# Table rows gathered two and three stages later, target rows all in earlier, and blank matmuls inside a row chain of a graph network kernel

## The chip, the core and the metric

The kernel runs on one NeuronCore of a Trainium2 chip. It has five engines, each with an instruction queue of its own: TensorE (PE, the matmuls; its weight loads are a row of their own, PEld), VectorE (DVE), ScalarE (ACT), GpSimd (POOL) and SyncE (SP, which issues transfers). ACT and POOL issue transfers as well, and the indirect ones, where a column of indices says which rows are read or written, are all issued by POOL. Engines wait for each other by semaphores. The metric is the device time of one launch in microseconds, the median of three runs.

## The reference, cut to what matters

Five columns come in: node rows `x` (50000 x 64), `src` and `dst` (25000 edges, sorted by `dst`), edge attributes and edge weights. Four layers stand in a row, each with a layer norm and a relu ahead of it and added to `x` behind it:

```python
edge_index = jnp.stack([src, dst])
h = jnp.maximum(_layernorm(x, axis=-1), 0.0)
x = x + _L0_gnn_ref(h, edge_index)          # deviation of the messages at each target
h = jnp.maximum(_layernorm(x, axis=-1), 0.0)
x = x + _L1_gnn_ref(h, edge_index, edge_attr_64, ...)   # attention with 5 heads, two dense layers
h = jnp.maximum(_layernorm(x, axis=-1), 0.0)
x = x + _L2_gnn_ref(h, src, dst, edge_weight, 50000)    # rows src += weight * h[dst]
h = jnp.maximum(_layernorm(x, axis=-1), 0.0)
x = x + _L3_gnn_ref(h, src, dst, L3_gnn_W, L3_gnn_b)    # graph convolution, normed by both degrees
```

The first layer is, for each target node, the standard deviation over its messages `x[src]`; nodes that are no target get zero. The second ends in `_layernorm(x + h)`, with `h = (x @ fc_w + fc_b) @ fc1_w + fc1_b`.

## The kernel before

The edges are 200 tiles of 128 (NT), worked on in 25 chunks of 8 tiles (NCH, G). A tile has one edge on each of the 128 partitions. Since `dst` is sorted, a sum over the edges of a target is a matmul with a 0/1 matrix that VectorE makes by comparing a broadcast row of targets with a column of targets (L1031), and what crosses a tile border is carried by small stages of their own.

The program is a row of stages, each in a block that ends only when all five engines and the transfers that they wait for are done. In time order, and with what bears on the change:

- `tables` (L484): two one-hot matmuls for each tile make a table RT in memory. It has two numbers for each node: where its rows stand as a target, and how often it is a source. POOL gathers the first 112 of the 200 tiles of source rows XS here (L480).
- `dense` (L811): the layers on the node rows themselves, in 50 turns of VectorE, ScalarE and TensorE. Beside it, in its own queue, POOL gathers 200 tiles of table rows RO (two numbers for each edge, indexed by `src`), the other 88 tiles of XS and 56 tiles of target rows XD, in this order, and then waits for them all.
- a block of VectorE alone (L1113 to L1134): 12 dependent operations make from RO the index columns riI and gI and the degree column OD (`after_gather`), and a memset writes a column of ones into M.
- `first_messages` (l0a) with 72 gathers of XD, `carries`, and `means_and_squares` (l0c, the squares) with the last 72 of them. None of these reads RO, riI, gI or OD.
- `update` (l0e, the deviation stage, L1205): for each chunk VectorE makes the 0/1 matrix, scales the sums, waits for ScalarE's square root and adds to XD; then 8 operations (L1265) find for each edge whether its source comes again in the same or the next tile. They write a throw-away tile `hit` [P, 8, 256] and one column each of `lastR`. After the last chunk a chain of 18 small operations makes idY from them and from gI. POOL does two iotas here and is otherwise idle.
- the attention stages, which read riI first (L1619), and then `tails_and_sums` (l1g and l2a, the joined stage, L2018).

The joined stage runs in turns over the chunks (`turns_of_edges`), four chunks deep. In one turn TensorE's queue holds, in this order: three blank matmuls of 512 columns that keep it running (`keep`, L612), transposes of two tiles (L700), rows 0 and 1 of a chain, the 8 matmuls of the second layer (L717, into `pz`), rows 2 and 3, one blank, the 8 matmuls of the first (L728, into `py`), rows 4 and 5, the 16 matmuls of the next chunk's sums (L2195), and rows 6 and 7. A row of the chain is two float32 matmuls: one of this tile's messages with the 0/1 matrix of sources (L2205), and one that adds the row carried from the tile before (L2208). The second needs the copy of the row before, which ScalarE makes (L2170). POOL sends each row to memory with an adding indirect write (L2155). ScalarE's queue has the same order, with the root of the next message norm at its end (L2180), which VectorE waits for at the head of its next turn (L2112). Blanks write to the tile `pn`, which the transposes fill and ScalarE copies before the matmuls into `pz` may start.

Where the parts of the chain stand is set by hand, by calls of `between(part)` in `tail_pe` and `tail_act`, and part n is tiles 2n and 2n + 1:

```python
                            for j in range(2 * part, 2 * part + 2):
                                eng.matmul(pS[:, j % 2, 0:D], S2[:, u, j, :], m[:, u, j, :], start=True, stop=False)
```

Of the kernel before, what the change touches and what calls it, by code (L numbers as in the profile page):

```python
# [10 lines left out]
def gnn_program(nc, x, src, dst, edge_attr, edge_weight, Wl, bl, Wr, br, We, att, conv_bias,  # L11
# [15 lines left out]
    N, D = x.shape  # L27
# [125 lines left out]
    with top:  # L153
# [63 lines left out]
        RI = sb_in(early, "RI", [P, NT])  # L217
        gF = sb_in(early, "gF", [P, NT])
# [255 lines left out]
        XS_EARLY, XS_DENSE = 112, 88  # L474
        XD_DENSE, XD_FIRST = 56, 128
# [219 lines left out]
        def tail_pe(pe, q, w, k, flags, first, p=P, opened=False, between=lambda part: None):  # L695
# [13 lines left out]
            between(0)  # L709
# [10 lines left out]
            between(1)  # L720
# [10 lines left out]
            between(2)  # L731

        def tail_act(act, q, w, k, flags, p=P, between=lambda part: None):
# [23 lines left out]
            between(0)  # L757
# [3 lines left out]
            between(1)  # L761
# [3 lines left out]
            between(2)  # L765
# [45 lines left out]
        def dense():  # L811
# [3 lines left out]
            with st:  # L815
# [237 lines left out]
        def first_messages():  # L1053
# [3 lines left out]
            with st:  # L1057
# [7 lines left out]
                with nc.Block() as block:  # L1065
# [37 lines left out]
                    def _(pool):  # L1103
                        last_row = pool.to_reg(N - 1)
                        gather_tiles(pool, XD, x, dstG, XD_DENSE, XD_FIRST, last_row, s_g)
                        pool.wait_ge(s_g, 16 * (XD_FIRST - XD_DENSE))
# [6 lines left out]
        def after_gather(dve, step):  # L1113

            step(dve.tensor_scalar(RC[:, :], RO[:, :, 0], 0.0, None, ALU.is_equal))
            step(dve.tensor_scalar(RI[:, :], RC[:, :], float(FAR), -1.0, ALU.mult, ALU.add))
            step(dve.tensor_tensor(RI[:, :], RI[:, :], RO[:, :, 0], ALU.add))
            step(dve.tensor_copy(riI[:, :], RI[:, :]))
            step(dve.tensor_copy(gF[:, :], srcG[:, :]))
            step(dve.tensor_tensor(RCM[:, :], gF[:, :], RI[:, :], ALU.subtract))  # L1120
            step(dve.tensor_scalar(RCM[:, :], RCM[:, :], -float(N), None, ALU.add))
            step(dve.tensor_tensor(RCM[:, :], RCM[:, :], RC[:, :], ALU.mult))
            step(dve.tensor_scalar(RI[:, :], RI[:, :], float(N), None, ALU.add))
            step(dve.tensor_tensor(gF[:, :], RI[:, :], RCM[:, :], ALU.add))
            step(dve.tensor_copy(gI[:, :], gF[:, :]))

            step(dve.tensor_scalar(OD[:, :], RO[:, :, 1], 1.0, None, ALU.max))
# [10 lines left out]
        def means_and_squares():  # L1138
            st = phase()
            with st:  # L1140
# [65 lines left out]
        early.close()  # L1206
        carries("l0d", D, into=True)

        def update(name, table, emit, per, act_fn=None, w=D):
# [3 lines left out]
            with st:  # L1213
# [6 lines left out]
                hit = sb_in(st, name + "_hit", [P, G, 2 * P], bf16)  # L1220
# [5 lines left out]
                with nc.Block() as block:  # L1226
                    @block.gpsimd
                    def _(pool):
                        pool.iota(jI[:, :], [[1, P]], channel_multiplier=0)
                        pool.iota(pI_[:, :], [[1, 1]], channel_multiplier=1).then_inc(s_io, 1)  # L1230

# [14 lines left out]
                    def _(dve):  # L1246
# [9 lines left out]
                        def body(eng, i, u):  # L1256
# [7 lines left out]
                            for j in range(G):  # L1264
                                last = eng.scalar_tensor_tensor(  # L1265
                                    hit[:, j, :], S2[:, u, j:j + 2, :].rearrange("p g j -> p (g j)"),
                                    srcF[:, bass.ds(c * G + j, 1)], Wt[:, :], ALU.is_equal, ALU.mult,
                                    accum_out=lastR[:, bass.ds(c * G + j, 1)])
                            last.then_inc(s_w, 1)
                            eng.wait_ge(s_w, c + 1)  # L1270
# [3 lines left out]
                        step.base, step.k = per * NCH + 2, 0  # L1274
                        dve.tensor_scalar(goes[:, :], lastR[:, :], 0.0, None, ALU.is_equal)
# [50 lines left out]
        update("l0e", T1, deviation, 1, deviation_root)  # L1326

# [1146 lines left out]
```

## Time and profile before

| | before |
|---|---|
| median of 3 runs | 3642.58 us (3639.28 to 3642.79) |
| the profiled execution: its own time | 3636.97 us |
| its span | 3635.3 us |
| granted TensorE clock, mean | 0.769 |
| PE busy | 2171.2 us (60%), 12900 matmuls |
| PEld busy | 1612.3 us (44%) |
| DVE busy | 2440.7 us (67%), 5031 |
| ACT busy | 872.8 us (24%), 2257 |
| POOL busy | 2119.5 us (58%), 1847 |
| software queue of POOL's transfers | 68544 packets, 33.77 MB, 7.3% of the transfer engines' time |

No engine is busy over the whole span: the stages have different limits, and the blocks between them let nothing overlap. So the shares say little, and a change in one stage has to be read from that stage's own rows.
### The profile page before, as it was taken

The page shows a single profiled execution, that of the slowest core. Times are in us where ns is not written, and L with a number is a line of the kernel's source. Part 1 is how long each engine was busy: PE and PEld are TensorE (multiplying, and loading weights), DVE is VectorE, ACT ScalarE, POOL GpSimd, SP SyncE. Part 2 cuts the span into 40 slices and gives each one's busy share as a digit, 9 for nine tenths or more (in the row PEclk, how much of TensorE's full clock was granted, in tenths as well). Part 3 has the DMA queues.
Part 4 walks back from the last instruction along what each step waited for, and adds up shares of the span by engine and source line. Part 5 has one row for each costly group of instructions (what it writes and reads, how often), then busy time and mean ns, then how long its engine had stood idle before and what let it go on. Part 6 is the DMA issues. An engine that isn't in the chain of part 4 may idle for free. (4 is left out here: it accounts for less than half of the span.)

```text
span 3635.3 us, 50535 instructions
## 1 busy us (share of the span) xinstructions
PE 2171.2 (60%) x12900; PEld 1612.3 (44%) x12900; DVE 2440.7 (67%) x5031; ACT 872.8 (24%) x2257; POOL 2119.5 (58%) x1847
## 2 busy tenths in 40 slices
PE   2667777824754438888870488676766631114874
PEld 1224555513544325666650377555655521113552
DVE  7997888847757718999963699666666644553221
ACT  0003444412110015555530144322222200000000
POOL 4865777766720007777740356437676656773776
PEclk9999999965975579999985799865565655556986
DMA  2001222310335441111111100023333344333210
GB/s 98 17 14 45 59 62 74 74 33 22 124 101 183 149 87 32 31 31 31 31 50 1 36 0 1 13 69 58 52 52 56 52 114 140 113 108 84 66 65 30
DMA packets 155874, 223.40 MB, mean 61 GB/s; under 512 B 87605, under 2 KB 102521, under 8 KB 154146
## 3 DMA queue, kind: packets, MB, share of 16 engines
q1 hardware_dynamic: 80462, 174.94, 15.4%
q0 software_dynamic: 68544, 33.77, 7.3%
q10 hardware_dynamic: 6804, 13.97, 1.0%
q8 instruction: 23, 0.38, 0.0%
q14 instruction: 41, 0.34, 0.0%
HBM read 164.63 MB, written 63.98 MB: 63 GB/s over the span
## 5 line engine op out<-in xcount | busy, mean ns | idle before, releaser
L2155 POOL DMA_INDIRECT TT<-XS,idY x200 | 363.4, 1817 | 189.2 <-ACT XS L2170 113.5
L1619 POOL DMA_INDIRECT XS<-T,riI x200 | 230.2, 1151 | 324.2 <-issue 318.5
L1951 POOL TENSOR_TENSOR l1e_Gd<-XS,LG 128x320 f32 (+1 forms) x200 | 171.3, 877 | 273.4 <-POOLq L1943 165.9
L480 POOL DMA_INDIRECT XS<-in_x_dram,srcG x200 | 268.7, 1344 | 66.1 <-issue 66.1
L2287 POOL DMA_INDIRECT XS<-TT,gI x200 | 225.2, 1126 | 105.3 <-issue 61.8
L480 POOL DMA_INDIRECT RO<-RT,srcG x200 | 219.9, 1100 | 104.7 <-issue 63.5
L480 POOL DMA_INDIRECT XD<-in_x_dram,dstG x200 | 223.2, 1116 | 90.7 <-issue 63.2
L2447 POOL DMA_INDIRECT out_dram<-l3c_R,dstS x200 | 212.7, 1063 | 87.2 <-issue 62.1
L914 PE MATMUL l3a_en_ps<-M,l3a_en_sfl 128*2 (+1 forms) x400 | 46.6, 309 | 315.6 <-DVEq L2309 315.6
L1635 POOL TENSOR_TENSOR l1c_Y<-l1c_Y,attB 128x320 f32<-128x320 f32 x200 | 162.9, 815 | 94.2 <-ACT l1c_Y L1678 92.8
L612 PE MATMUL dn_blank<-ones 128*128 128x512 bf16 x798 | 202.2, 386 | 9.0 <-PEq L86 9.0
L577 PE MATMUL pT<-ohl,ohh 128*128 128x400 f16 x600 | 135.6, 369 | 114.7 <-DVE ohh L557 114.3
L914 PEld LDWEIGHTS l3a_en_ps<-M,l3a_en_sfl 128*2 128x2 f32 x400 | 38.5, 119 | 323.6 <-issue 322.5
L1989 PE MATMUL l1e_pC<-WlS,l1e_GT 128*128 128x64 f32 x1200 | 162.3, 273 | 24.7 <-ACT l1e_GT L2007 24.7
L1534 DVE TENSOR_REDUCE LG<-l1c_Y 128x650 f32 (+1 forms) x200 | 164.2, 821 | 4.7 <-POOL l1c_Y L1635 2.2
L1989 PEld LDWEIGHTS l1e_pC<-WlS,l1e_GT 128*128 128x128 f32 x1200 | 151.9, 194 | 33.2 <-ACT l1e_GT L2007 30.6
L1929 DVE TENSOR_TENSOR l1e_G<-M,LG 128x320 f32 (+1 forms) x200 | 150.8, 793 | 19.5 <-PE l1e_pC L1989 18.6
L1040 PE MATMUL l0e_s_ps<-M,l0e_s_S 128*128 (+1 forms) x400 | 91.5, 424 | 105.6 <-DVE l0e_s_S L1031 105.6
L1590 PE MATMUL l1c_pY<-WA,l1c_ABT 128*128 128x325 f32 x400 | 145.7, 446 | 1.9 <-ACT l1c_DT L1662 1.9
L1593 PE MATMUL l1c_pY<-WS,l1c_ABT 128*128 128x325 f32 x400 | 142.7, 439 | 0.0
L1591 PE MATMUL l1c_pY<-WBr,l1c_DT 128*128 128x325 f32 x400 | 142.7, 439 | 0.0
L577 PEld LDWEIGHTS pT<-ohl,ohh 128*128 128x128 f16 x600 | 54.9, 105 | 195.3 <-DVE ohh L557 158.0
(450 smaller groups left out, 6247.8 us busy)
## 6 DMA issues: line engine op xcount, KB each, us to landing
l0e_S<-srcP SPq DMA_DIRECT2D x25, 576.0 KB
l0c_s_S<-dstP SPq DMA_DIRECT2D x25, 512.0 KB
l0e_s_S<-dstP SPq DMA_DIRECT2D x25, 512.0 KB
l1c_S<-dstP SPq DMA_DIRECT2D x50, 256.0 KB
l1g_S<-dstP SPq DMA_DIRECT2D x25, 512.0 KB, 4.7
XS<-srcP SPq DMA_DIRECT2D x25, 512.0 KB, 3.9
l3c_s_S<-dstP SPq DMA_DIRECT2D x25, 512.0 KB
M<-in_x_dram SPq DMA_DIRECT2D x25, 448.0 KB
```

Of the source, the lines that this page charges most:

```text
L480: pool.indirect_dma_start(out=to[:, t_, :], out_offset=None, in_=table, in_offset=bass.IndirectOffsetOnAxis(ap=index[:, t_:t_ + 1], axis=0 ...
L577: last = pe.matmul(pT[:, n, 0:NN], ohh[:, u, j, a, :], ohl[:, u, j, b, :], start=first and j == 0, stop=stop and j == U - 1)
L612: pe.matmul(to[:, :], ones3[:, :], ones3[:, :].unsqueeze(1).broadcast_to([P, 4, P]), start=True, stop=True)
L1534: eng.tensor_reduce(LG[:, :, bass.ds(m, 1), :].rearrange("p k a h -> p k (a h)"), Y[:, j % 2], AX.X, ALU.add).then_inc(s_red, 1)
L1619: pool.indirect_dma_start(out=XS[:, t_, :], out_offset=None, in_=T1, in_offset=bass.IndirectOffsetOnAxis(ap=riI[:, t_:t_ + 1], axis=0), bo ...
L1635: pool.tensor_tensor(y, y, by_head(attB[:, :]), ALU.mult).then_inc(s_yp, 1)
L1929: last = eng.tensor_tensor(Gs[:, hf % 2, j, 0:H, :], M[:, bass.ds(t_, 1), 0:D].broadcast_to([P, H, D]), LG[:, 0, bass.ds(t_, 1), :].rearra ...
L1951: last = eng.tensor_tensor(Gd[:, hf % 2, j, :, :], XS[:, bass.ds(t_, 1), :].broadcast_to([P, H, D]), LG[:, 1, bass.ds(t_, 1), :].rearrange ...
L1989: last = eng.matmul(pC[:, j * D:(j + 1) * D], GT[:, j % 2, f, :], WlS[:, f, :], start=f == 0, stop=f == 2)
L2155: pool.indirect_dma_start(out=TT, out_offset=bass.IndirectOffsetOnAxis(ap=idY[:, t_:t_ + 1], axis=0), in_=R[:, v % 2, j, :], in_offset=Non ...
L2287: pool.indirect_dma_start(out=XS[:, t_, :], out_offset=None, in_=TT, in_offset=bass.IndirectOffsetOnAxis(ap=gI[:, t_:t_ + 1], axis=0), bou ...
L2447: pool.indirect_dma_start(out=out, out_offset=bass.IndirectOffsetOnAxis(ap=dstS[:, t_:t_ + 1], axis=0), in_=R[:, c % 2, j, :], in_offset=N ...
```

## The change

It has three parts.

1. The gathers are dealt out anew. Tiles gathered by POOL, in queue order:

| stage | before | after |
|---|---|---|
| tables | XS 112 | XS 104 |
| dense | RO 200, XS 88, XD 56 | XS 96, XD 130 |
| first messages | XD 72 | XD 70 |
| squares | XD 72 | RO 95 |
| deviation | none | RO 105 |

2. The 12 operations on RO move from the block ahead of the first messages to the end of VectorE's work in the deviation stage, behind a wait for the 105 gathers. They use the tile `t` as scratch instead of two columns of their own, and one wait of the chain is gone. To make room for RO, `hit` is half as large, so that the 8 operations of a chunk write to it in two rounds with a semaphore wait between them.

3. In the joined stage the chain has three parts of 3, 3 and 2 rows, behind the matmuls into `pz`, behind those into `py` and behind the next chunk's sums; no part stands between the transposes and `pz` now. One blank matmul stands between the two matmuls of every row, ahead of the wait for the copy.

```diff
-        XS_EARLY, XS_DENSE = 112, 88
-        XD_DENSE, XD_FIRST = 56, 128
+        XS_EARLY, RO_SQUARES = 104, 95
+        XD_DENSE = 130
...
                 tr(q["ph"], q["h"]).then_inc(q["h_transposed"], 1)
-            between(0)
             keep(pe, q["blank"], of_n)
...
                 last.then_inc(q["z_ready"], 1)
-            between(1)
+            between(0)
             keep(pe, q["blank"], of_h)
...
                 last.then_inc(q["y_ready"], 1)
-            between(2)
+            between(1)
...
-                        gather_tiles(pool, RO, RT, srcG, 0, NT, last_row, s_g)
                         gather_tiles(pool, XS, x, srcG, XS_EARLY, NT, last_row, s_g)
                         gather_tiles(pool, XD, x, dstG, 0, XD_DENSE, last_row, s_g)
-                        pool.wait_ge(s_g, 16 * (NT + NT - XS_EARLY + XD_DENSE))
+                        pool.wait_ge(s_g, 16 * (NT - XS_EARLY + XD_DENSE))
...
-                step = Steps(dve, "ri_dve")
-                after_gather(dve, step)
-                step(dve.memset(M[:, :, D:W1], 1.0))
+                s_one = sem("ones_column")
+                dve.memset(M[:, :, D:W1], 1.0).then_inc(s_one, 1)
+                dve.wait_ge(s_one, 1)
...
-                        gather_tiles(pool, XD, x, dstG, XD_FIRST, NT, last_row, s_g)
-                        pool.wait_ge(s_g, 16 * (NT - XD_FIRST))
+                        gather_tiles(pool, RO, RT, srcG, 0, RO_SQUARES, last_row, s_g)
+                        pool.wait_ge(s_g, 16 * RO_SQUARES)
...
-                hit = sb_in(st, name + "_hit", [P, G, 2 * P], bf16)
+                hit = sb_in(st, name + "_hit", [P, G // 2, 2 * P], bf16)
+                s_g = sem(name + "_gathered")
...
+                        last_row = pool.to_reg(N - 1)
+                        gather_tiles(pool, RO, RT, srcG, RO_SQUARES, NT, last_row, s_g)
...
-                            last.then_inc(s_w, 1)
-                            eng.wait_ge(s_w, c + 1)
+                                if j % (G // 2) == G // 2 - 1:
+                                    last.then_inc(s_w, 1)
+                                    eng.wait_ge(s_w, c * 2 + j // (G // 2) + 1)
                             eng.sem_inc(s_sf, 1)
...
+                        dve.wait_ge(s_g, 16 * (NT - RO_SQUARES))
+                        of_t = t[:, :, :, :].rearrange("p u g d -> p (u g d)")
+                        lone, row, other = (of_t[:, n * NT:(n + 1) * NT] for n in range(3))
+                        step(dve.tensor_scalar(lone, RO[:, :, 0], 0.0, None, ALU.is_equal))
...
+                        step(dve.tensor_scalar(OD[:, :], RO[:, :, 1], 1.0, None, ALU.max))
...
+                CHAIN = (range(0, 3), range(3, 6), range(6, G))
...
-                            for j in range(2 * part, 2 * part + 2):
+                            for j in CHAIN[part]:
                                 eng.matmul(pS[:, j % 2, 0:D], S2[:, u, j, :], m[:, u, j, :], start=True, stop=False)
+                                keep(eng, q["blank"], 1)
                                 of = R[:, u, j - 1, :] if j else R[:, 1 - u, G - 1, :]
```

TensorE's queue in one turn of the joined stage, from the transposes on, before (`ph` and `pn` take transposes, `pS` the rows of the chain, `l2a_row` is the semaphore that ScalarE's copy raises; names of other semaphores are those of earlier stages that had the same number; a float32 matmul stands as one row here and runs as two in the trace):

```order
L700 MATMUL l1g_t_ph<-ident,XS 128x128 x3
L2203 ISA
L2205 MATMUL l2a_pS<-XS 128x64 [waits dn_dve]
L151 REGISTER_ALU
L2208 MATMUL l2a_pS<-XS 128x64 [waits l2a_row]
L2205 MATMUL l2a_pS<-XS 128x64
L151 REGISTER_ALU
L2208 MATMUL l2a_pS<-XS 128x64 [waits l2a_row]
L715 MATMUL l1g_t_pz<-biasR,ones 128x512 [waits dn_dev2,dn_n_transposed]
L717 MATMUL l1g_t_pz<-BD,XS 128x128 x4
L2205 MATMUL l2a_pS<-XS 128x64
```

The same place in the changed queue (L698, L712, L714 and L2209 are L700, L715, L717 and L2208 of before, and L610 is a blank):

```order
L698 MATMUL l1g_t_ph<-ident,XS 128x128 x3
L712 MATMUL l1g_t_pz<-biasR,ones 128x512 [waits dn_dev2,dn_n_transposed]
L714 MATMUL l1g_t_pz<-BD,XS 128x128 x4
L2203 ISA
L2205 MATMUL l2a_pS<-XS 128x64 [waits dn_dve]
L610 MATMUL l1g_t_pn<-ones 128x512
L2209 MATMUL l2a_pS<-XS 128x64 [waits l2a_row]
L2205 MATMUL l2a_pS<-XS 128x64
L610 MATMUL l1g_t_pn<-ones 128x512
L151 REGISTER_ALU
L2209 MATMUL l2a_pS<-XS 128x64 [waits l2a_row]
```

The matmuls into `pz` have moved ahead of the chain's first rows, and each row has a blank ahead of its wait.

VectorE's queue in the deviation stage, in the middle of a chunk's 8 operations, before (`ISA` rows are register work, here the addresses of the next column):

```order
L1265 SCALAR_TENSOR_TENSOR l0e_hit,l0e_last<-l0e_S,srcF,l0e_Wt 128x256
L1265 ISA
L1265 SCALAR_TENSOR_TENSOR l0e_hit,l0e_last<-l0e_S,srcF,l0e_Wt 128x256
L1265 ISA
L1265 SCALAR_TENSOR_TENSOR l0e_hit,l0e_last<-l0e_S,srcF,l0e_Wt 128x256
```

And in the changed queue, from the third operation to the fifth (the semaphore named is `s_w` of the diff, under an earlier stage's name):

```order
L1246 SCALAR_TENSOR_TENSOR l0e_hit,l0e_last<-l0e_S,srcF,l0e_Wt 128x256
L1246 ISA
L1246 SCALAR_TENSOR_TENSOR l0e_hit,l0e_last<-l0e_S,srcF,l0e_Wt 128x256
L1252 ISA
L1246 ISA [waits dn_n_transposed]
L1246 SCALAR_TENSOR_TENSOR l0e_hit,l0e_last<-l0e_S,srcF,l0e_Wt 128x256
```

The register work of the fifth operation now stands behind the wait for the fourth.

## Rows read from the trace of the kernel before

**Rows 1.** Timeline around the end of the dense stage: start, length (us), engine, line.

```profile
746.27 0.41 SPq L603 DMA_DIRECT2D TT<-M  x1
784.28 1.00 POOL L480 DMA_INDIRECT XD<-in_x_dram,dstG  x1 [0.30 <-issue]
788.12 0.27 DVE L1115 TENSOR_SCALAR RC<-RO 128x200 f32<-128x200 f32 x1 [42.39 <-PEq L86]
792.34 0.23 DVE L1134 MEMSET M<- 128x200 f32 x1 [0.25 <-DVE OD L1127]
```

**Rows 2.** The tile RO: ns shortest/median/longest, first and last start (us).

```profile
L480 POOL DMA_INDIRECT RO<-RT,srcG x200: 992/997/1500, 295.6 to 577.7; - x100
```

**Rows 3.** Timeline, a gather of the tables stage.

```profile
250.37 1.85 POOL L480 DMA_INDIRECT XS<-in_x_dram,srcG  x1 [0.30 <-issue]
```

**Rows 4.** Timeline of the squares stage: first and last gather, and its end.

```profile
913.54 0.99 POOL L480 DMA_INDIRECT XD<-in_x_dram,dstG  x1 [18.64 <-POOLq L86]
...
1019.16 1.02 POOL L480 DMA_INDIRECT XD<-in_x_dram,dstG  x1 [0.30 <-issue]
...
1050.27 0.25 ACTq L934 DMA_DIRECT2D FLd<-l0c_e_ev  x1
1052.43 0.73 SPq L955 DMA_DIRECT2D l0d_fl<-FLd  x2
```

**Rows 5.** Timeline of the deviation stage: one chunk, and the tail's first operation.

```profile
1102.16 0.63 ACT L1324 ACTIVATE l0e_t<-l0e_t 128x512 f32<-128x512 f32 x1 [6.65 <-DVE l0e_t L1316]
1102.94 0.69 DVE L1319 TENSOR_TENSOR XD<-XD,l0e_t 128x512 f32 x1 [0.81 <-ACT l0e_t L1324]
...
1107.09 0.48 DVE L1265 SCALAR_TENSOR_TENSOR l0e_hit<-l0e_S,srcF,l0e_Wt 128x256 bf16<-128x256 f32 x1
1107.49 0.08 DVE L1265 DVE_READ_ACCUMULATOR l0e_hit<-l0e_S,srcF,l0e_Wt  x1
...
1264.12 0.27 DVE L1275 TENSOR_SCALAR l0e_goes<-l0e_last 128x200 f32<-128x200 f32 x1
```

**Rows 6.** The tile of the message norm in the joined stage, columns as in rows 2.

```profile
L2112 DVE RECIPROCAL l2a_s<-l2a_s x25: 202/202/204, 2393.0 to 2938.2; 128x8 f32<-128x8 f32 x25
```

**Rows 7.** Waits from 2420 to 2930 us: total, times, longest (us).

```profile
DVE l2a_s L2112 <- ACT l2a_s L2180: 155.6, 22, 9.6
...
POOL TT L2155 <- ACT XS L2170: 95.0, 34, 6.6
```

**Rows 8.** Stretches: length, then busy PE, PEld, DVE, ACT, POOL; PEclk; DMA share, GB/s.

```profile
2584.57:2606.19 21.62, 13.66 (x78) 11.82 (x76) 14.80 (x25) 5.75 (x17) 11.75 (x7) 0.65 0.31 58
2606.19:2632.20 26.01, 18.84 (x79) 16.61 (x80) 14.93 (x26) 5.86 (x17) 20.36 (x12) 0.50 0.33 53
2614.65:2631.80 17.15, 17.06 (x75) 16.19 (x75) 7.10 (x12) 4.00 (x12) 13.21 (x8) 0.50 0.23 13
...
2599.50:2605.40 5.90, 5.62 (x45) 5.16 (x45) 1.32 (x2) 1.60 (x6) 5.07 (x4) 1.00 0.28 17
```

**Rows 9.** Timeline of TensorE in the joined stage, at half and at full clock.

```profile
2621.04 0.64 PE L2205 MATMUL l2a_pS<-XS 128*128 128x64 f32 x2
2621.56 0.69 PE L2208 MATMUL l2a_pS<-XS 128*128 128x64 f32 x2
2622.04 0.63 PE L612 MATMUL l1g_t_pn<-ones 128*128 128x512 bf16 x1
2622.47 1.91 PE L728 MATMUL l1g_t_py<-BDj,XS 128*128 128x128 f32 x8
...
2647.69 0.38 PE L612 MATMUL l1g_t_pn<-ones 128*128 128x512 bf16 x1
2647.91 1.05 PE L728 MATMUL l1g_t_py<-BDj,XS 128*128 128x128 f32 x8
...
2649.19 0.39 PE L2205 MATMUL l2a_pS<-XS 128*128 128x64 f32 x2
2649.76 0.43 PE L2208 MATMUL l2a_pS<-XS 128*128 128x64 f32 x2 [0.18 <-ACT XS L2170]
```

More of the change, by code:

```diff
@@ L756, in tail_act @@
                 act.activation(q["hT"][:, :, 0:p], c3(q["ph"]), ACT.Copy).then_inc(q["hT_ready"], 1)
-            between(0)
             if two:
@@ L760, in tail_act @@
                 act.activation(q["sq2"][0:p], g3(q["pz"][:, 1 - k, :]), ACT.Square).then_inc(q["squared2"], 1)
-            between(1)
+            between(0)
             if one:
@@ L764, in tail_act @@
                 act.activation(q["sq1"][0:p], g3(q["py"][:, k, :]), ACT.Square).then_inc(q["squared1"], 1)
-            between(2)
+            between(1)
         TAIL_STEPS = 9
@@ L1104, in _ @@
                         last_row = pool.to_reg(N - 1)
-                        gather_tiles(pool, XD, x, dstG, XD_DENSE, XD_FIRST, last_row, s_g)
-                        pool.wait_ge(s_g, 16 * (XD_FIRST - XD_DENSE))
+                        gather_tiles(pool, XD, x, dstG, XD_DENSE, NT, last_row, s_g)
+                        pool.wait_ge(s_g, 16 * (NT - XD_DENSE))
                     @block.sync
@@ L1205, in gnn_program @@
         means_and_squares()
-        early.close()
         carries("l0d", D, into=True)
@@ L1265, in body @@
                                 last = eng.scalar_tensor_tensor(
-                                    hit[:, j, :], S2[:, u, j:j + 2, :].rearrange("p g j -> p (g j)"),
+                                    hit[:, j % (G // 2), :], S2[:, u, j:j + 2, :].rearrange("p g j -> p (g j)"),
                                     srcF[:, bass.ds(c * G + j, 1)], Wt[:, :], ALU.is_equal, ALU.mult,
                                     accum_out=lastR[:, bass.ds(c * G + j, 1)])
-                            last.then_inc(s_w, 1)
-                            eng.wait_ge(s_w, c + 1)
+                                if j % (G // 2) == G // 2 - 1:
+                                    last.then_inc(s_w, 1)
+                                    eng.wait_ge(s_w, c * 2 + j // (G // 2) + 1)
                             eng.sem_inc(s_sf, 1)
@@ L1274, in _ @@
                         step.base, step.k = per * NCH + 2, 0
+                        dve.wait_ge(s_g, 16 * (NT - RO_SQUARES))
+                        of_t = t[:, :, :, :].rearrange("p u g d -> p (u g d)")
+                        lone, row, other = (of_t[:, n * NT:(n + 1) * NT] for n in range(3))
+                        step(dve.tensor_scalar(lone, RO[:, :, 0], 0.0, None, ALU.is_equal))
+                        step(dve.tensor_scalar(row, lone, float(FAR), -1.0, ALU.mult, ALU.add))
+                        step(dve.tensor_tensor(row, row, RO[:, :, 0], ALU.add))
+                        dve.tensor_copy(riI[:, :], row)
+                        step(dve.tensor_copy(other, srcG[:, :]))
+                        step(dve.tensor_tensor(other, other, row, ALU.subtract))
+                        step(dve.tensor_scalar(other, other, -float(N), None, ALU.add))
+                        step(dve.tensor_tensor(other, other, lone, ALU.mult))
+                        step(dve.tensor_scalar(row, row, float(N), None, ALU.add))
+                        step(dve.tensor_tensor(row, row, other, ALU.add))
+                        step(dve.tensor_copy(gI[:, :], row))
+                        step(dve.tensor_scalar(OD[:, :], RO[:, :, 1], 1.0, None, ALU.max))
                         dve.tensor_scalar(goes[:, :], lastR[:, :], 0.0, None, ALU.is_equal)
@@ L1326, in gnn_program @@
         update("l0e", T1, deviation, 1, deviation_root)
+        early.close()
         def attributes():
@@ L2176, in turn @@
                             if four:
-                                rows(eng, w - 3, 1 - u, 3)
+                                rows(eng, w - 3, 1 - u, 2)
                             if three:
@@ L2203, in sums @@
                                 eng.wait_ge(s_m, v * 2 + 3)
-                            for j in range(2 * part, 2 * part + 2):
+                            for j in CHAIN[part]:
                                 eng.matmul(pS[:, j % 2, 0:D], S2[:, u, j, :], m[:, u, j, :], start=True, stop=False)
+                                keep(eng, q["blank"], 1)
                                 of = R[:, u, j - 1, :] if j else R[:, 1 - u, G - 1, :]
@@ L2209, in sums @@
                                     .then_inc(s_d, 1)
-                            if part == 3:
+                            if part == 2:
                                 eng.wait_ge(s_d, (v + 1) * G)
@@ L2220, in turn @@
                             if four:
-                                sums(eng, w - 3, 1 - u, 3)
+                                sums(eng, w - 3, 1 - u, 2)
                         keep(pe, q["blank"], START)
```

15 lines of the change are left out of this document (removed).

## The prediction

> **What bounds the kernel now.** I read the page's slices first, for the stages, and then the timeline at each border, since only what ends a block last counts. At the end of the dense stage [rows 1] the last store is issued at 746.27 and VectorE's next work starts at 788.12: between them POOL alone works, its last gather issued at 784.28. The stage is bound by its queue of gathers. The gathers themselves are short, 0.99 to 1.5 us [rows 2], with a mean pitch of (784.28 - 295.6) / 343 = 1.425 us [rows 1, 2]. In the squares stage [rows 4] the 72 gathers have a pitch of (1019.16 - 913.54) / 71 = 1.488 and end 30 us before the last transfer at 1050.27: VectorE, not POOL, binds it. The deviation stage runs at VectorE's pace as well, with 8 operations a chunk at 0.41 us each [rows 5].
>
> Then the waits of the joined stage [rows 7]. VectorE waits 155.6 us at the head of its turns for ScalarE's root, 22 times, some 7 us in each: the circle VectorE, TensorE, ScalarE, VectorE sets the turn. POOL waits 95.0 us for the rows' copies, so it has slack, 4.4 us of a turn. The stretches [rows 8] show what is odd: turns with nearly the same matmuls (78 and 79) last 21.62 and 26.01 us. TensorE's first 8.46 us of a turn are VectorE's head (2614.65 - 2606.19), then comes the matmul part. In the short turn the granted clock goes to 1.00 (2.4 GHz) from 2599.50 on, 14.93 into the turn and 6.47 into the matmul part; in the long one it is 0.50 (1.2 GHz) all through, with PE counted busy 17.06 of 17.15 us. The pair's mean is 23.82. The 24 distances of [rows 6] average 22.7; if 20 are full turns (476 us), 69 are left for 4 draining ones, 17 each, so I count 20.
>
> **Part 1, the dense stage and the block.** 226 gathers at 1.425 last 322 us and end at 618, far ahead of the stores. The stage now ends with its store: 746.27 + 0.41, and then as long to the next stage as the last gather took from its end (788.12 - 785.28 = 2.84): 749.5. With the block's own start the memset comes at about 750.5, where it was at 792.34. That is **-41.8**: 37.6 of waiting and 4.2 of operations, which stand again below. The bounds are -43 (no second for the start) and -38 (the stores land late). What is late next here is ScalarE's and VectorE's dense work, which nothing here shortens. The tables stage loses 8 gathers and the first messages 2, beside work that outlasts them: 0.
>
> **Part 2, squares.** The stage takes 95 gathers in place of 72. At 1.488 to the end of VectorE's work near 1048, and 1.30 when alone (1.00 and 0.30 of issue), the last starts at 1052.6; with 1.00 and 2.84 the stage ends at 1056.4 where the next began at 1052.43: **+4**. Lower end: at 1.30 throughout it is over at 1037 and costs 0. Upper end: at the pitch of the tables stage, 2.15 [rows 3], it would be 913.5 + 204 + 3.8 = 1121, +69. The 72 gathers of this very stage are the nearest row.
>
> **Part 3, deviation.** 105 gathers at 1.488 last 156 us. They can start no earlier than 1052.4 and surely before the chunk at 1102.16 [rows 5]; even from there they end at 1258, ahead of the tail at 1264.12 plus what is added below. Cost 0, the cover being VectorE's chunks; below 0 nothing is to be had. At 2.15 they take 226 us and end at 1281 to 1331 with the landing, against 1270: +11 to +61. The 12 operations cost there what they did in the block, 792.34 - 788.12, some **+4.2** less what two that pair up save: +4. The split of `hit`: operations follow at 0.41, since a read of the accumulator overlaps the next. The fifth now waits for the end of the fourth (0.48), and an operation starts 0.15 after a release (ScalarE ends 1102.79, VectorE starts 1102.94 [rows 5]): 0.64 in place of 0.41, 0.23 a chunk, 25 times, **+5.7**. What is queued behind it is the rest of `hit` and the next chunk's compare; the sums behind that wait for VectorE anyway, so nothing hides it. Ends: 0.11 (the register work runs ahead) and 0.30, so +2.9 to +7.5.
>
> The Trainium skill bears on the pitch (SBUF — State Buffer, "Who interferes with whom"): a VectorE operation with two SBUF inputs contends with a GpSimd instruction that reads SBUF. The squares stage compares broadcast rows all through at 1.488, well short of 2.15. Should the rule bite in deviation, whose `hit` has two such inputs, the time would be that of rival D; by the rows' pitch it is the forecast's.
>
> **Part 4, the joined stage.** At half clock a blank costs 0.43 (2622.04 to 2622.47 [rows 9]), at full clock 0.22 (2647.69 to 2647.91). A row's second matmul waits for the copy: at full clock it starts 0.57 after the first in place of about 0.22, a wait of 0.35; at half clock 0.52 after it, where the matmul needs about 0.43, a wait of 0.09. So at full clock the blank hides in the wait of the five rows that have one ahead in their part, and only the first rows of the three parts show it, one of them beside ScalarE's squares: +0.44. In-part waits are five in place of four: +0.35. Together +0.79 at full clock. At half clock the blank shows with 0.34 eight times, +2.7, and +0.35 again: +3.1.
>
> The other side is the clock. The matmul part now begins with transposes, the bias and the eight matmuls of `pz` with no wait for a copy between them (the order of the changed queue), and blanks fill the rows' waits. In the short turn the work behind the rise takes 21.62 - 14.93 = 6.69 us, where the long turn's takes 17.55 - 6.47 = 11.08 from the same place: a factor of 0.604. If the clock rises x us into the matmul part, a turn is 8.46 + x + 0.604 (17.55 - x) + 0.79. With x as in the short turn, 6.47: 22.4. With x = 2.34, the bias and eight matmuls of rows 9 at half clock (0.43 + 1.91): 20.8. I take 21.9 (x = 5.2), nearer to the rise that is seen than to one that is not. Against 23.82 that is -1.9 in 20 turns: **-38** (-28 to -60). POOL's floor is 23.8 - 4.4 = 19.4 a turn, below all of these. If no rise comes, the cover is gone; that is rival B.
>
> The row that bears on this is again the long turn: PE counted busy 17.06 of 17.15 us and a clock of 0.50, though its transposes and matmuls are those of the short one. The Trainium skill (TensorE: Matmul & The Clock Gate, "Part 4: PE-mode transpose") says that transposes don't count as PE-busy the same way as matmuls. By that rule the new order gives less, since what moved ahead stands right behind transposes; the sum by it is rival E's, by the rows' the -38.
>
> **Sum**: -41.8 + 4 + 4 + 5.7 - 38 = -66. The profiled execution is 3636.97, so 3571. It stood 5.6 below the median of 3642.58, so the median is forecast at **3576**; the times below carry the 5.6.
>
> **Rivals.**
> B, slower: the blanks cost and the clock doesn't pay. Short and long turns go on as now; short ones grow by 1.2 (0.79 and the third first row), long ones by 3.1, 2.15 in the mean, 20 times, +43. The total is then -41.8 + 13.7 + 43 = +15: 3657. It decides from a mean growth of 28 / 20 = 1.4 us a turn on. For it: the long turn, busy throughout and at 0.50. Against: the rows' waits stand ahead of `pz` now, and leave. If no turn rises at all, it is 29.1 a turn, +106, 3720.
> C: the joined stage stays at its 23.8, since the rows, all later in the turn now, let POOL's writes run late and these hold the next copies (`s_y`). For it: POOL is busy 20.36 of 26.01 us in the long turn. Against: 95.0 us of slack. Then -28: 3614.
> D: gathers beside VectorE's two-input operations go at 2.15 and the deviation's wait shows, +35 in the middle of its ends: 3611. Against: only the tables stage has such durations.
> E: the clock rises in each turn, but 2 us later than in the short one (x = 8.47): 8.46 + 8.47 + 5.48 + 0.79 = 23.2, -12 in all in place of -38: 3602. For it: more of a turn's steady work lies behind `pz` than ahead of it.
>
> **How the numbers follow.** Forecast 75%, B 6% (with its worse form), C 6%, D 5%, E 6%, anything else 2%. The forecast's own ends are 3554 (x = 2.34) and about 3592 (x = 6.47 with squares at some +8); C, D and E lie at 3602 to 3614. The range 3555 to 3616 leaves out B and a little on either side. A measurement of this kernel tells 0.2%, 7.3 us, from no change. Slower by that needs B or two of C to E at their worst: 6%. Within it 2%. Faster 92%: parts 1 to 3 alone give -28.
>
> **What would show it.** Part 1: the block's memset near 750.5 and POOL idle ahead of it. Part 2: the last RO gather near 1052.6. Part 3: pitch near 1.49 there, no wait of VectorE ahead of the 12 operations, and a distance of 0.64 between the fourth and fifth `hit`. Part 4: distances of the message norm near 21.9 and alike, a mean clock of about 0.7 in a turn, and waits of the second matmuls for the copy nearly gone. It is wrong if turns still alternate, if VectorE waits for POOL in deviation, or if squares end on gathers later than 1060.

## The result: faster, by half of what was forecast

| | before | changed |
|---|---|---|
| median | 3641.28 us (3639.28 to 3642.79, 4 runs) | 3608.59 us (3607.49 to 3612.63, 4 runs) |
| ratio to before | | 0.9913, 95% interval 0.9895 to 0.993 |
| span of the profiled execution | 3635.3 us | 3606.6 us |

The change takes 33 us (0.9%); 66 were forecast, and 3608.59 lies in the upper part of the forecast range of 3555 to 3616. A second set, in experiment 8, gave 3605.34 against 3640.49, ratio 0.9893 (0.9876 to 0.9909), so the gain is between 33 and 35 us by the medians. A ratio is estimated from the single runs, not from the two medians, and differs from their quotient by up to 0.1%.

The head of the page, and the clock's row, of the changed kernel:

```profile
span 3606.6 us, 50980 instructions
...
PE 2129.3 (59%) x13100; PEld 1558.4 (43%) x13100; DVE 2456.8 (68%) x5031; ACT 873.0 (24%) x2257; POOL 2096.4 (58%) x1847
...
PEclk9998999966965569999985799887777765556886
```

Busy times tell nothing again; VectorE is even busier than before by 16.1 us, which will be explained. The clock's row shows slices 28 to 32, all in the joined stage, at 7 tenths. A table by stage was made from the trace: each stage runs from its first work to the first work of the next.

| stage, us | before | changed | difference | second trace | forecast |
|---|---|---|---|---|---|
| up to the first messages (dense, block) | 793.5 | 753.3 | -40.2 | -41.1 | -41.8 |
| squares | 139.6 | 152.0 | +12.4 | +13.6 | +4 |
| deviation | 199.9 | 208.3 | +8.4 | +8.4 | +9.7 |
| joined stage and its end | 650.8 | 633.3 | -17.5 | -21.1 | -38 |
| all others | 1851.5 | 1859.7 | +8.2 | +10.4 | 0 |
| span | 3635.3 | 3606.6 | -28.7 | -29.8 | -66 |

The two big terms are the first and the fourth. The first came as worked out; the fourth came at about half. The squares cost three times what was forecast. The last but one row is made of stages that the change leaves alone, but for two gathers fewer in the first messages (110.4 and 110.8 us): over the traces of this study the first half of the attention (l1c) lasted 687.7 to 693.9 us, the stage of totals (l3a) 302.7 to 308.4. The trace of before has 690.3 and 303.1, those of the changed kernel 693.3 and 691.2, 306.9 and 308.4. Why they scatter was not tried.

**The end of the dense stage**, timeline of the changed kernel; the answer to [rows 1]:

```profile
747.80 0.41 SPq L601 DMA_DIRECT2D TT<-M  x1
752.20 0.23 DVE L1112 MEMSET M<- 128x200 f32 x1 [4.95 <-PEq L86]
```

POOL's gathers are gone from this border. The memset comes 4.4 us after the last store's issue, where it came 46.1 us after it.

**The end of the squares stage**, timeline of the changed kernel, gathers of POOL and the last store of ScalarE; the answer to [rows 4]:

```profile
1012.52 0.25 ACTq L929 DMA_DIRECT2D FLd<-l0c_e_ev  x1
1013.68 1.00 POOL L478 DMA_INDIRECT RO<-RT,srcG  x1 [0.30 <-issue]
1025.27 0.97 SPq L950 DMA_DIRECT2D l0d_fl<-FLd  x2
```

The last gather was forecast 139.1 us behind the first and came 139.7 behind it. But the next stage then starts 10.6 us after this gather's end and not 2.84. The rows of instructions at the block's end (L1128), queue instructions included, show who holds it; columns are the count, shortest/median/longest ns, first and last start:

```profile
L1128 ACTq DRAIN  x1: 8/8/8, 1014.0 to 1014.0; - x1
L1128 POOLq COMPARE_BRANCH  x1: 38/38/38, 1016.1 to 1016.1; - x1
L1128 POOLq DRAIN  x1: 7802/7802/7802, 1016.3 to 1016.3; - x1
```

```profile
L835 POOLq DRAIN  x1: 463/463/463, 786.8 to 786.8; - x1
...
L1149 POOLq DRAIN  x1: 5924/5924/5924, 1023.9 to 1023.9; - x1
```

The 2.84 us of the prediction came from the one border where the drain takes 0.46. The second row, 5.92 us long and hidden by 22 us of VectorE's work, was there to be read, and so was the tables stage's, 9.20 us behind 112 gathers.

**A turn's start in the joined stage**, timeline of the changed kernel:

```profile
2646.54 1.55 POOL L2155 DMA_INDIRECT TT<-XS,idY  x1 [0.30 <-issue]
2647.53 1.86 POOL L2147 TENSOR_TENSOR XS<-XD,cD 128x512 f32<-128x512 f32 x1
...
2647.94 0.20 DVE L2112 RECIPROCAL l2a_s<-l2a_s 128x8 f32<-128x8 f32 x1 [5.72 <-ACT l2a_s L2180]
2648.27 1.16 DVE L2113 TENSOR_TENSOR l2a_s<-l2a_s,ewF 128x8 f32<-128x8 f32 x1
...
2649.46 0.69 DVE L2114 SCALAR_TENSOR_TENSOR XS<-XS,l2a_s 128x512 f32<-128x512 f32 x1
```

and of the kernel before:

```profile
2604.92 1.87 POOL L2147 TENSOR_TENSOR XS<-XD,cD 128x512 f32<-128x512 f32 x1
...
2606.19 0.20 DVE L2112 RECIPROCAL l2a_s<-l2a_s 128x8 f32<-128x8 f32 x1 [5.33 <-ACT l2a_s L2180]
2606.53 0.28 DVE L2113 TENSOR_TENSOR l2a_s<-l2a_s,ewF 128x8 f32<-128x8 f32 x1
```

L2113 multiplies 8 columns, a tiny operation. It ends, in both traces, when POOL's addition L2147 ends: 2648.27 + 1.16 = 2649.43 behind 2647.53 + 1.86 = 2649.39, and 2606.81 behind 2606.79. So it goes wherever the product lasts over 0.2 us, 11 times before and 21 times now: it ends 0.03 to 0.04 us behind the addition. Before, the addition reached 0.6 to 0.7 us into every second turn (0.9 and 1.1 in two others) and was over ahead of the rest; now it reaches 1.0 to 1.6 us into nearly every turn (2.7 and 3.2 in two). The groups of the joined stage, busy us and mean ns, first before, then changed:

```profile
L2113 DVE TENSOR_TENSOR l2a_s<-l2a_s,ewF 128x8 f32<-128x8 f32 x25 | 6.7, 268 | 2.9
```

```profile
L2113 DVE TENSOR_TENSOR l2a_s<-l2a_s,ewF 128x8 f32<-128x8 f32 x25 | 23.3, 932 | 2.9
```

That is 16.6 us more, on the path that sets the turn: the 16.1 us of VectorE's busy time.

**The clock** of three turns in a row, changed kernel, the answer to [rows 8]:

```profile
2603.16:2625.13 21.97, 12.56 (x86) 10.34 (x83) 15.79 (x26) 5.77 (x17) 14.20 (x11) 0.77 0.38 60
2625.13:2647.94 22.81, 14.23 (x88) 11.72 (x89) 15.59 (x26) 5.82 (x17) 14.19 (x11) 0.78 0.35 57
2647.94:2671.16 23.22, 13.90 (x86) 11.73 (x83) 15.70 (x25) 5.82 (x17) 14.75 (x11) 0.78 0.33 57
```

The granted clock goes to 1.00 (2.4 GHz) in every turn; no turn stays at 0.50. The stretch from 2430 to 2880 us, first of before, then of the changed kernel, has it at 0.58 and 0.77 in the mean:

```profile
2430.00:2880.00 450.00, 302.96 (x1473) 266.40 (x1473) 281.09 (x473) 109.97 (x323) 304.53 (x172) 0.58 0.32 55
```

```profile
2430.00:2880.00 450.00, 272.37 (x1704) 225.79 (x1705) 311.43 (x501) 115.79 (x341) 291.39 (x180) 0.77 0.35 56
```

### The profile page after: what moved, and what is told of

Read it like the earlier page. It is cut to its first block and busy times, and to the rows that moved or that the text cites. A ratio compares the mean times of both kernels' runs of the same rounds, so it can differ in the third digit from the quotient of the medians.

```text
span 3606.6 us, 50980 instructions
## 1 busy us (share of the span) xinstructions
PE 2129.3 (59%) x13100; PEld 1558.4 (43%) x13100; DVE 2456.8 (68%) x5031; ACT 873.0 (24%) x2257; POOL 2096.4 (58%) x1847
## 5 line engine op out<-in xcount | busy, mean ns | idle before, releaser
L2155 POOL DMA_INDIRECT TT<-XS,idY x200 | 332.2, 1661 | 202.8 <-ACT XS L2170 132.5
L478 POOL DMA_INDIRECT XD<-in_x_dram,dstG x200 | 220.3, 1102 | 202.5 <-POOLq L86 138.7
L478 POOL DMA_INDIRECT RO<-RT,srcG x200 | 229.2, 1146 | 82.9 <-issue 60.9
L610 PE MATMUL dn_blank<-ones 128*128 128x512 bf16 x798 | 203.5, 388 | 9.1 <-PEq L86 9.1
L1928 DVE TENSOR_TENSOR l1e_G<-M,LG 128x320 f32 (+1 forms) x200 | 148.7, 783 | 21.5 <-PE l1e_pC L1988 20.5
L698 PE MATMUL l1g_t_pn<-ident,XS 128*128 128x128 f32 x100 | 27.0, 422 | 196.1 <-DVE XS L788 196.1
```

The costliest lines, as they stand in the source:

```text
L478: pool.indirect_dma_start(out=to[:, t_, :], out_offset=None, in_=table, in_offset=bass.IndirectOffsetOnAxis(ap=index[:, t_:t_ + 1], axis=0 ...
L610: pe.matmul(to[:, :], ones3[:, :], ones3[:, :].unsqueeze(1).broadcast_to([P, 4, P]), start=True, stop=True)
L1928: last = eng.tensor_tensor(Gs[:, hf % 2, j, 0:H, :], M[:, bass.ds(t_, 1), 0:D].broadcast_to([P, H, D]), LG[:, 0, bass.ds(t_, 1), :].rearra ...
L2155: pool.indirect_dma_start(out=TT, out_offset=bass.IndirectOffsetOnAxis(ap=idY[:, t_:t_ + 1], axis=0), in_=R[:, v % 2, j, :], in_offset=Non ...
```

## Experiments

Ratios are to the kernel before on the same chip. "Joined" is the joined stage of the table above (650.8 before, 633.3 and 629.7 in the two traces of the changed kernel).

**1. Fewer gathers in the squares stage.**

```diff
-        XS_EARLY, RO_SQUARES = 104, 95
+        XS_EARLY, RO_SQUARES = 104, 86
```

> Changed kernel, but 86 table-row gathers in the squares stage instead of 95 (the deviation stage takes 114). Theory (POOL's drain): between the last gather's landing and the next stage stands a drain of POOL of 7.8 us, whose length goes with the number of gathers in the stage (72: 5.92, 95: 7.80, 112: 9.20, some 0.082 each). With 86 the last gather starts some 12 us earlier, the drain takes about 7.1 and is over before ScalarE's last store; the next stage starts near 1016 in place of 1025.3, and the kernel is 9 us faster than the changed one (ratio to the kernel before 0.989). Rival (the 10 us are a fixed cost of this border, for example code that is fetched there at 1025.5): the next stage starts at 1023 or later and the time stays as it is, 0.991.

Measured: 3582.2 us, ratio 0.9853 (0.9837 to 0.9869). The squares stage went from 152.0 to 141.2 us. The rows at its end:

```profile
L1128 POOLq DRAIN  x1: 7067/7067/7067, 1000.0 to 1000.0; - x1
...
L1128 ACTq DRAIN  x1: 8/8/8, 1010.5 to 1010.5; - x1
```

POOL is done at 1007.0, before ScalarE. The 10.8 us belong to the gathers and their drain, not to the border. The span was 27.5 us shorter than that of the changed kernel; the other 16.7 lie in stages with the same code, and are the scatter named above (l1c 687.7 us here, for one).

**2. POOL's addition two writes earlier.**

```diff
-                                if j == G // 2 and w < NCH:
+                                if j == 2 and w < NCH:
```

> Changed kernel, but POOL's addition of the chunk (XB, 1.87 us) in the joined stage stands two rows earlier in its queue, behind two of a chunk's writes in place of four. Theory (contention): in the changed kernel this addition runs across the turn's start, and VectorE's small product of two operands there takes 1015 ns (median) in place of 167, 0.85 us in each turn. Moved two writes earlier, it ends some 3 us before the turn does, where VectorE waits: the product goes back to about 170 ns, full turns from 22.6 to 21.8 us, and the joined stage is 17 us shorter, ratio 0.987. Rival 1 (the turn is set by clock and matmuls, and the product's time would only become waiting): turns stay at 22.6, 0.991. Rival 2 (writes behind the earlier addition come late and hold the next copies): turns of 23 or more, slower than the changed kernel.

Measured: 3569.76 us, ratio 0.9818 (0.9801 to 0.9834), joined 604.7: 28.6 less than the first trace of the changed kernel, 25.0 less than the second. Timeline of POOL ahead of a turn that starts at 2608.14, and the group of L2113:

```profile
2604.04 1.86 POOL L2147 TENSOR_TENSOR XS<-XD,cD 128x512 f32<-128x512 f32 x1
2606.07 1.56 POOL L2155 DMA_INDIRECT TT<-XS,idY  x1 [0.17 <-issue]
```

```profile
L2113 DVE TENSOR_TENSOR l2a_s<-l2a_s,ewF 128x8 f32<-128x8 f32 x25 | 4.2, 167 | 2.9
```

The addition ends 2.2 us ahead of the turn, and the product takes 167 ns again. 19.1 us of the 28.6 are the product's own; the rest, 6 to 9.5 us, wasn't forecast. Experiment 9 bears on it.

**3. The changed kernel without the blanks in the rows.**

```diff
-                                keep(eng, q["blank"], 1)
```

> Changed kernel without the blank between the two matmuls of each row; the three parts of 3, 3 and 2 rows stay. Theory (the order raises the clock: transposes and the eight matmuls of pz without a wait between them): the clock still rises in each turn, turns stay within 0.5 us of 22.6, the stage within 10 us of that of the changed kernel, rather 2 to 6 us shorter since the first rows of parts have no blank ahead. Rival (the blanks raise it): short and long turns alternate as before, the mean is 23.6 or more, and the stage is 20 us or more longer.

Measured: 3591.87 us, ratio 0.9876 (0.986 to 0.9893), joined 628.2. The same stretch as above:

```profile
2430.00:2880.00 450.00, 261.04 (x1568) 222.10 (x1567) 313.36 (x498) 114.80 (x345) 296.76 (x182) 0.75 0.33 56
```

The clock rises in each of the full turns without a blank in the rows, though three turns of 24 took over 24 us, with the rise 9.3 to 9.5 us into the matmul part where it otherwise came after 2.9 to 5.5. The order of the parts is enough for a rise in every turn. The stage's length, 1.5 to 5.1 us below that of the changed kernel, is hardly clear of the 3.6 us between that kernel's two traces.

**4. The third part of the change alone.**

```diff
-                            for j in range(2 * part, 2 * part + 2):
+                            for j in CHAIN[part]:
...
+                                keep(eng, q["blank"], 1)
```

(with the calls of `between` as in the change, and all gathers as before)

> Kernel before with only the third part of the change (three parts of rows and a blank in each row). Theory (the parts of the change are independent): the joined stage is 17 to 18 us shorter than before, as in the trace of the changed kernel, and nothing else moves: ratio 0.995. Rival (the two stages' gains come together, for example by the phase in which the clock is at the joined stage's start): the stage gains less than 8 or over 28 us.

Measured: 3612.54 us, ratio 0.9931 (0.9914 to 0.9947), joined 630.8: -20.0, beside -17.5 and -21.1 in the whole change. The joined stage gains the same without the other two parts.

**5. Blanks in the rows of the kernel before, parts as they were.**

```diff
+                                if part:
+                                    keep(eng, q["blank"], 1)
                                 of = R[:, u, j - 1, :] if j else R[:, 1 - u, G - 1, :]
```

> Kernel before with a blank between the two matmuls of rows 2 to 7 only; the four parts of two rows stay where they were, and so do all gathers. Theory (the new order raises the clock, the blanks don't): short and long turns go on alternating, blanks cost 0.34 each at half clock, the joined stage is 10 to 35 us longer than before (650.8), ratio 1.003 to 1.010. Rival (blanks raise the clock where they stand in enough rows): the clock rises in each turn, mean granted clock of the stage 0.7 or more in place of 0.58, the stage is 10 us or more shorter.

Measured: 3614.05 us, ratio 0.9926 (0.9909 to 0.9942), joined 620.7: 30.1 less than before, and less than with the whole third part. Two turns in a row:

```profile
2594.80:2616.47 21.67, 14.24 (x87) 12.11 (x85) 14.70 (x25) 5.82 (x17) 15.34 (x9) 0.76 0.33 60
2616.47:2639.21 22.74, 14.14 (x83) 12.80 (x83) 14.94 (x26) 5.83 (x17) 17.39 (x11) 0.70 0.34 58
```

The theory was wrong here. Blanks alone raise the clock in every turn as well, and where the parts stay, POOL's writes keep their places and L2113 keeps its 171 ns (median). Either edit is enough for the clock, and done together they give it once: the order alone takes 22.6 us off the stage, the blanks alone 30.1, both 17.5 to 21.1.

**6. Three edits on the changed kernel**: those of 1 and 2, and in the deviation stage

```diff
                             for j in range(G):
+                                if j >= G // 2:
+                                    eng.wait_ge(s_w, c * G + j - G // 2 + 1)
...
-                                if j % (G // 2) == G // 2 - 1:
-                                    last.then_inc(s_w, 1)
-                                    eng.wait_ge(s_w, c * 2 + j // (G // 2) + 1)
+                                last.then_inc(s_w, 1)
+                            eng.wait_ge(s_w, c * G + G)
```

> Changed kernel with three edits: 86 gathers in the squares stage; POOL's addition two writes earlier in the joined stage; and in the deviation stage a count raised by each of the 8 operations, so that the fifth waits for the first and not for the fourth. Theory (the costs are separate): -10.8 in the squares stage, -28.6 in the joined one as in the two single runs, and the 0.23 us between the fourth and the fifth operation vanish, 25 times, -5.7 in the deviation stage (208.3 to 202.6); in all 45 us below the changed kernel, span near 3561, ratio near 0.977. Rival for the third edit: register work for the wait costs as much in each operation as the halt did once, and the stage stays at 208 or is longer.

Measured: 3561.71 us, ratio 0.9779 (0.976 to 0.9797), span 3562.7. Deviation 202.5 us in place of 208.3, squares 141.0, joined 603.2. Waiting for the operation whose place is overwritten, and not for the last one issued, takes the cost of the split away.

**7. The same without the blanks in the rows.**

> The kernel with those three edits, and without the blank in each row of the joined stage. Theory (the order alone raises the clock, and first rows of parts pay for their blank): another 3 to 6 us off the joined stage, ratio near 0.976. Rival (near the edge the blanks matter: without them one turn in seven had a late rise and took 24.8 us): with the faster turns more rises come late, and the stage is as long as with blanks or longer.

Measured: 3544.75 us, ratio 0.9727 (0.9711 to 0.9744), joined 589.9, 13.3 less than with blanks: more than expected. Its distances of the message norm are 20.47 to 20.51 in 14 turns in a row, and the clock rises 11.0 to 11.1 us into each; then one turn takes 23.14 with the rise at 17.9, and the next ones 20.9 and 20.7. With this kernel the joined stage is 60.9 us shorter than before, and the whole 2.7%: faster than both kernels of this case.

**8. The changed kernel once more**, on the chip of 5, 6 and 7.

> The changed kernel once more, on the chip of the next three. Theory: its trace of 3606.6 us held some 9 us of scatter in stages that the change doesn't touch or where the four later kernels agree with each other (start of the first messages 753.3 against 750 to 751, the attention stage of 693 against 688 to 691, the totals of 307 against 303); a second trace gives about 3598 and a ratio near 0.989. Rival: these are the changed kernel's own, and it gives 3606 again.

Measured: 3605.34 us, span 3605.5. The expectation failed: the scatter between stages came to the same sum. The start of the first messages was 752.4, but the totals took 308.4. The difference of 8 to 10 us in untouched stages is in both traces of the changed kernel, and 307.4 for the totals also in the kernels of 6 and 7, while those of 1 to 3, which have the same code there, had 302.7 to 303.7. What sets it stays open.

**9. POOL's addition earlier in the kernel before.**

> Kernel before with POOL's addition two writes earlier in the joined stage and nothing else. Theory (the gain of the same edit in the changed kernel came from the contention at the turn's start): before, the small product takes 167 ns at the median already, there is nothing to win, and the stage stays within 5 us of 650.8. Rival (the addition delays writes or other work wherever it stands late): 10 us or more are gained here too.

Measured: 3634.59 us, ratio 0.9968 (0.995 to 0.9987), joined 641.0, -9.8. Neither bound held. Turns are 0.1 to 0.3 us shorter, and four times two short ones follow each other (such as 21.59 and 21.29), which happened once before. So part of what experiment 2 won can be this: a head of the turn that is shorter by 0.1 to 0.3 us (8.21 to 8.35 in place of 8.31 to 8.56), and another place of the rise in the turn. That the same 9.8 us stand in both was not shown.

**10 and 11. 113 and 114 gathers in the squares stage.** The drain lasted 5.77, 5.92, 7.07, 7.80, 8.55 and 9.20 us for 70, 72, 86, 95, 104 and 112 gathers, and 9.28 for 226 but 0.46 for 344.

> Changed kernel with 113 table-row gathers in the squares stage in place of 95. The drains seen so far are 5.77, 5.92, 7.07, 7.80, 8.55, 9.20 us for 70, 72, 86, 95, 104, 112 gathers in a stage, but 9.28 for 226 and 0.46 for 344: a line of 0.045 + 0.0817 each fits all eight if the count starts anew after every 113. Theory (count in rounds of 113): 113 gathers end near 1038, and the drain is the longest there is, 9.28 us. Rival (it saturates near 9.2 for another reason, the time that has passed for instance): not told apart by this run alone, which gives 9.2 to 9.3 either way.

> The same with 114 gathers. Theory (count in rounds of 113): the drain is 0.13 us, so that one gather more, 1.3 to 1.5 us, makes the stage some 7.7 us shorter than with 113. Rival (it saturates, or what was seen at 344 has to do with the 40 us in which POOL worked alone): 9.2 to 9.3 us again, and the stage is 1.4 us longer than with 113.

Measured, the drain at the stage's end with 113 and with 114 gathers:

```profile
L1128 POOLq DRAIN  x1: 9272/9272/9272, 1038.8 to 1038.8; - x1
```

```profile
L1128 POOLq DRAIN  x1: 127/127/127, 1045.7 to 1045.7; - x1
```

9.27 and 0.13: as worked out from the line with a new start after every 113. One block falls out. The first half of the attention gathers 200 tiles of other rows (`T`, by `riI`), all landed before the drain; the line gives 0.045 + 87 x 0.0817 = 7.15 us, and the trace of before has 8.11:

```profile
L1469 POOLq DRAIN  x1: 8109/8109/8109, 1882.0 to 1882.0; - x1
```

What sets the difference stays open. The stage, though, was 5.3 us shorter (177.5, 172.2) and not 7.7; most of the gap is the 114th gather, issued 4.19 us behind the 113th and not 1.30. Both kernels took 3629 us in one run each; their squares stage is 20 to 25 us longer than the changed kernel's, by gathers that stand outside VectorE's work.

## Why the prediction missed by half

In the first trace some 37 us of the forecast 66 are missing: 20.5 in the joined stage, 8.4 in the squares, 8.2 in the stages left alone, 1.6 in the first part, less 1.3 that the deviation stage did better. That the time lies within the forecast range is luck: the range reached above the forecast's own end of 3592 for rivals C, D and E, and none of these came.

- **Part 1** (-41.8): -40.2 and -41.1. Right, and by the step that was named: the stage ends with its store. This store was 1.5 us later than before.
- **Part 2** (+4): +12.4 and +13.6. The number of gathers and their end were right to 0.6 us. The term that failed is "1.00 and 2.84": from the last gather's end to the next stage it is 10.6 us, of which 7.80 are POOL's drain. The range's lower end (0) and upper end (+69) were about the pitch only, and none was about the border. Mis-sized by 8 to 10 us.
- **Part 3** (+9.7): +8.4. The gathers hid, and the rival with late gathers didn't come: the first of the 12 operations starts at 1240.62, 0.16 us behind the end of the last `hit` operation, as the tail's first did before. The distance between fourth and fifth operation is 0.65 (1100.98 to 1101.63; 0.644 in the median), forecast 0.64, so that 25 of them are 6.0 us; experiment 6 gave 5.8 back.
- **Part 4** (-38): -17.5 and -21.1. The forecast that the clock rises in every turn was right, and the rise's place about so: 2.9, 4.9 and 5.9 us into the matmul part in the three turns shown, 2.8 to 6.1 in the full turns, forecast 5.2. The forecast turn was 21.9; the first 21 distances of the changed kernel average (525.7 - 50.4) / 21 = 22.6, with 50.4 for the last three. The step that failed is the head of the turn. It was carried over as 8.46 us, measured where POOL's addition ends 0.6 us into a turn, and measures 9.40, 9.24 and 9.32 in the three turns shown. With the rows later in the turn the writes are later (the fourth starts 20.3 to 21.7 us into a full turn, where it started at 19.3 to 20.0), the addition behind the fourth write slides across the turn's start, and L2113 waits for it: 16.6 us of the missing 17 to 20.5. With the addition moved (experiment 2) the head is 8.2 to 8.3 again. The prediction had looked at POOL's lateness as a rival (C), but only at what its writes would hold, and took its slack of 95.0 us [rows 7] as the answer. The base was also a little high: the first 21 turns before average 23.64, not 23.82. And one sign failed, that the waits of the second matmuls for the copy would be nearly gone. From 2420 to 2930 us their weight loads waited, total us, times, longest, first before, then changed:

```profile
PEld l2a_pS L2208 <- ACT XS L2170: 9.5, 37, 0.3
```

```profile
PEld l2a_pS L2209 <- ACT XS L2170: 22.4, 107, 0.3
```

So the blanks covered little of the wait; without them (experiment 3) the same row has 23.6 us. They cost 13.3 us of the stage by experiments 6 and 7, 0.63 us a full turn, where the sum had 0.44 at full clock.
- The reason given for the clock was half right: the new order does raise it (experiment 3), but blanks alone do so too (experiment 5), which had been put down only as a cost.

The Trainium skill (SBUF — State Buffer, "Who interferes with whom") says that a VectorE instruction with two SBUF inputs contends with a GpSimd instruction that reads SBUF. The prediction weighed this for the gathers alone, beside which it cost little here: pitch 1.30 alone and (1013.68 - 873.97) / 94 = 1.49 beside the compares; no run shows that the compares make this difference. The trace agrees where GpSimd itself computes: L2113, with both inputs in SBUF, lasted 1.16 us in place of 0.17 and ended with the addition. The reciprocal ahead of it, with one input, took its usual 0.20 beside the same addition.

The Trainium skill (TensorE: Matmul & The Clock Gate, "Part 4: PE-mode transpose") says that a transpose in TensorE's transpose mode doesn't count as PE-busy the same way. The prediction put rival E, 3602, beside this. The rows here show transposes as matmuls with `ident`, and no run shows whether they are of that form. The rival's time is close to the one measured, its mechanism isn't what happened: the clock rose 2.8 to 6.1 us into the matmul part and not 8.47, and the kernel of experiment 2, with the same order on TensorE and the rise after 2.7 to 6.1 us, has full turns of 21.4 us in the mean, below the 21.9 forecast.

## What to carry to other kernels

When work moves later in a turn, follow each engine's queue to what stands behind it, and ask which tiny operation of another engine it will now lie beside. Where two edits serve one end, run each alone: here either gave the clock. The order without the blanks, with POOL's addition moved along, took 60.9 us off the joined stage; with the blanks too it was 47.6, and with both but the addition left in its place 17.5 to 21.1. The blanks alone with the addition moved were not run.

## What the runs showed of the hardware

- POOL's drain after the gathers of `x` and RT is 0.045 + 0.0817 us for each gather of the block, counted anew after every 113: 9.27 us at 113, 0.13 at 114. Ten counts fit, from 70 to 344. The 200 gathers of the attention don't (8.11 us, the line gives 7.15), nor do the adding writes: 4.60 us for 200.
- A product of 128 x 8 lasts up to 2.38 us instead of 0.17 when POOL adds 128 x 512 at the same time (2.56 in experiment 3), and ends 0.03 to 0.04 us behind the addition.
- TensorE's clock in this loop settles into a pattern with the turns: before, 21.62 and 26.01 in turn, with the change 21.9, 22.8 and 23.2, with the fastest version 20.48 in 14 turns in a row. A shift of 0.2 us in the turn's head changed the pattern (experiment 9).
